# A Mamba and feed-forward block on one core: the state's last column is copied by GpSimd instead of ScalarE, with a new static order for all engines

### What is the reference?

```python
def step(state, xs):                       # one row in time
    d_t, B_t, C_t, u_t = xs
    dA = jnp.exp(d_t[..., None] * A)
    state = dA * state + (d_t * u_t)[..., None] * B_t[:, None, :]
    y_t = jnp.einsum('bdn,bn->bd', state, C_t)
    return (state, y_t)
...
y = jnp.swapaxes(ys, 0, 1) + u * D_param
y = y * jax.nn.silu(gate)
return y @ W_out.T
...
h = jax.nn.silu(gate) * up                 # feed-forward, on the same xn
out = jnp.einsum('bsm,hm->bsh', h, W_down)
...
x = x + attn(xn) + ffn(xn)
```

### What does the change do?

In the 128 steps of the first chunks, `times_c` on GpSimd now begins with the copy to `state`, waits for that copy by the same semaphore as before, and then multiplies. `keep` on ScalarE is gone. The places in `SLOT` and the choice of PSUM banks in `BANK_OF` are new throughout; three of the tables are shown cut short.

```diff
-FIRST, LAST = -513, 8406
+FIRST, LAST = -513, 8409
...
-    "soft.add": (-28, 65, 641, 1185, 1668, 2177, 2689, 3265, 3729, 4209, 4705, 5313, 5825, 6241, 6785, 7441,),
+    "soft.add": (-28, 81, 657, 1169, 1681, 2161, 2689, 3249, 3729, 4209, 4737, 5297, 5809, 6257, 6769, 7409,),
...
-    "DN.a": (1009, 1010, 1905, 1906, 3225, 3226, 4065, 4066, 5393, 5394, 6209, 6210, 7313, 7314, 7961, 7962,),
+    "DN.a": (1017, 1018, 1913, 1914, 3225, 3226, 4065, 4066, 5377, 5378, 6145, 6146, 7297, 7298, 7929, 7930,),
...
-    "DTT": (1, 2, 2, 0,),
+    "DTT": (1, 1, 1, 2,),
...
             def times_c(s):
                 c, p, n, k = step(s)
                 pool.wait_ge(s_scan[0], s + 1)
                 pool.wait_ge(s_scan[1], s + 1)
                 if c % 2 == 0:
+                    pool.tensor_copy(state[:, Q * p:Q * p + Q, n:n + 1], unit[:, s % UNITS, :, T - 1:T]).then_inc(s_keep, 1)
                     pool.wait_ge(s_keep, kept(c, p, n))
                 pool.wait_ge(s_crow[s % CROWS], rounds(s, CROWS))
                 pool.tensor_tensor(unit[:, s % UNITS], unit[:, s % UNITS],
                                    crow[:, s % CROWS].unsqueeze(1).broadcast_to([P, Q, T]), ALU.mult).then_inc(s_c, 1)
...
-            def keep(s):
-                c, p, n, k = step(s)
-                if c % 2 == 0:
-                    act.wait_ge(s_scan[0], s + 1)
-                    act.wait_ge(s_scan[1], s + 1)
-                    act.copy(state[:, Q * p:Q * p + Q, n:n + 1], unit[:, s % UNITS, :, T - 1:T]).then_inc(s_keep, 1)
...
-                if not late and 0 <= s - 1 < STEPS:
-                    keep(s - 1)
                 if not late and 0 <= s < STEPS:
                     decay(s, 1)
                     load_rows(s)
```

More of the change, by code:

```diff
@@ L36 @@
 TICK = 16
-FIRST, LAST = -513, 8406
+FIRST, LAST = -513, 8409
 SLOT = {
[6 rows of a table removed]
-    "DN.a": (1009, 1010, 1905, 1906, 3225, 3226, 4065, 4066, 5393, 5394, 6209, 6210, 7313, 7314, 7961, 7962,),
-    "DTT": (-108, 1574, 3621, 5732,),
-    "DTT.e": (-102, 1570, 3617, 5731,),
[7 rows of a table removed]
[L57 to L62, removed]
[6 rows of a table added]
+    "DN.a": (1017, 1018, 1913, 1914, 3225, 3226, 4065, 4066, 5377, 5378, 6145, 6146, 7297, 7298, 7929, 7930,),
+    "DTT": (-108, 1574, 3621, 5732,),
+    "DTT.e": (-102, 1570, 3617, 5730,),
[7 rows of a table added]
+    "GT.g": (-20, 81, 449, 657, 1201, 1281, 1561, 1633, 1937, 2001, 2681, 2754, 3265, 3361, 3601, 3729, 4113, 4193, 4753, 4826,
+        5026, 5441, 5713, 5817, 6225, 6273, 6833, 6913, 6977, 7481, 7617, 8202,),
+    "GT.t": (-31, 65, 449, 641, 1187, 1281, 1553, 1633, 1937, 1985, 2674, 2754, 3265, 3361, 3585, 3713, 4097, 4193, 4738, 4833,
+        5025, 5441, 5697, 5809, 6209, 6273, 6817, 6913, 6977, 7473, 7617, 8197,),
+    "HD": (-465, -198, 1409, 3521,),
+    "LN.r": (-479, -211, 2337, 4385,),
@@ L63 @@
     "LN.s": (-513, -505, -497, -489, -291, -275, -248, -220, 1465, 1497, 1593, 1625, 3513, 3609, 3673, 3705,),
-    "LN.x": (-465, -460, -455, -449, -198, -189, -184, -178, 2369, 2385, 2386, 2401, 4417, 4433, 4434, 4449,),
-    "SSM": (-207, -200, -194, -187, -181, -174, -168, -161, 1505, 1506, 1507, 1508, 1509, 1510, 1537, 1538, 3521, 3553, 3554,
-        3555, 3556, 3557, 3558, 3559, 5634, 5635, 5636, 5637, 5638, 5665, 5666, 5667,),
+    "LN.x": (-465, -460, -455, -449, -198, -189, -184, -178, 2385, 2386, 2401, 2417, 4433, 4434, 4449, 4465,),
@@ L67 @@
+    "SSM": (-207, -200, -194, -187, -181, -174, -168, -161, 1474, 1475, 1505, 1506, 1507, 1508, 1537, 1538, 3521, 3553, 3554,
+        3555, 3556, 3557, 3558, 3559, 5633, 5634, 5635, 5636, 5637, 5638, 5665, 5666,),
     "SSM.n": (1537, 3585, 5697,),
-    "SSM.q": (-152, 1513, 3537, 5649,),
-    "SSM.r": (-145, 1506, 3546, 5658,),
-    "SSM.w": (-148, 1505, 3545, 5657,),
[6 rows of a table removed]
-    "UP.h": (-112, -110, -102, -7, 58, 129, 161, 217, 353, 385, 481, 545, 609, 673, 849, 1041, 1049, 1156, 1217, 1268, 1273,
[5 rows of a table removed]
@@ L83 @@
-    "UP.t": (-140, -127, -113, -27, 33, 81, 145, 161, 225, 257, 433, 497, 593, 658, 833, 1025, 1041, 1153, 1217, 1265, 1281,
[5 rows of a table removed]
-    "UP.v": (-118, -115, -107, -15, 57, 121, 153, 185, 345, 377, 475, 537, 603, 665, 833, 1025, 1042, 1154, 1209, 1266, 1270,
[18 rows of a table removed]
-    "UT.c": (-390, -365, -339, -314, -289, -266, -235, -207, 209, 401, 529, 689, 1137, 1249, 1345, 1409, 2561, 2626, 2737,
-        2817, 2897, 3297, 3393, 3457, 4609, 4705, 4785, 4881, 4929, 5073, 5489, 5537,),
-    "UT.t": (-358, -333, -307, -277, -252, -223, -192, -173, 321, 489, 625, 769, 1185, 1282, 1379, 1442, 2610, 2674, 2769,
-        2851, 2961, 3330, 3426, 3490, 4642, 4740, 4833, 4914, 5009, 5154, 5522, 5571,),
@@ L112 @@
-    "UT.u": (-351, -325, -300, -268, -242, -214, -185, -168, 354, 505, 641, 793, 1201, 1274, 1378, 1434, 2609, 2682, 2769,
-        2850, 2969, 3329, 3418, 3482, 4641, 4737, 4825, 4913, 5017, 5177, 5522, 5569,),
-    "WD": (-427, -402,),
-    "WE": (8278, 8291, 8303, 8316, 8328, 8341, 8353, 8366,),
-    "WE.a": (8289, 8314, 8339, 8364,),
[3 rows of a table removed]
-    "WO.a": (2337, 2338, 2521, 2522, 4369, 4370, 4545, 4546, 6401, 6402, 6657, 6658,),
-    "WP": (8001, 8002, 8003, 8004, 8005, 8006, 8081, 8082, 8083, 8084, 8085, 8086,),
@@ L122 @@
-    "WP.a": (8065, 8066, 8187, 8191,),
-    "XH": (-418, 1571, 3761, 5905,),
-    "XH.l": (-378, -370, -362, -354, 1665, 1666, 1667, 1873, 3873, 3889, 3905, 3921, 5921, 5937, 5953, 5969,),
-    "XT": (-442, -439, -435, -430, 97, 99, 129, 131, 2401, 2433, 2465, 2467, 4450, 4481, 4513, 4545,),
-    "XT.e": (-437, -433, -429, -423, 98, 113, 129, 146, 2433, 2449, 2481, 2497, 4481, 4513, 4545, 4561,),
-    "YB": (593, 641, 1090, 1153, 1697, 1699, 2145, 2146, 2627, 2689, 3169, 3234, 3650, 3682, 4193, 4194, 4705, 4707, 5249,
-        5313, 5698, 5700, 6241, 6242, 6753, 6785, 7362, 7409, 7746, 7777, 8263, 8266,),
@@ L129 @@
-    "YB.y": (593, 602, 1073, 1137, 1665, 1681, 2161, 2162, 2625, 2657, 3153, 3217, 3633, 3665, 4194, 4195, 4689, 4690, 5233,
[3 rows of a table removed]
-    "Z.e": (-83, -71, 1, 2, 545, 577, 1057, 1121, 1601, 1602, 2113, 2145, 2593, 2611, 3105, 3185, 3634, 3665, 4130, 4163, 4641,
-        4643, 5201, 5249, 5745, 5761, 6177, 6209, 6690, 6737, 7345, 7377,),
-    "du1": (-33, 81, 657, 1201, 1681, 2193, 2705, 3281, 3745, 4225, 4721, 5329, 5841, 6257, 6801, 7457,),
-    "soft": (-64, 34, 609, 1154, 1649, 2161, 2641, 3201, 3681, 4194, 4673, 5281, 5793, 6227, 6754, 7393,),
@@ L137 @@
-    "soft.add": (-28, 65, 641, 1185, 1668, 2177, 2689, 3265, 3729, 4209, 4705, 5313, 5825, 6241, 6785, 7441,),
-    "ud": (-344, -319, 82, 97, 657, 659, 1089, 1105, 1681, 1697, 2193, 2209, 2689, 2690, 3137, 3153, 3649, 3650, 4226, 4241,
-        4738, 4739, 5185, 5186, 5681, 5697, 6258, 6273, 6786, 6801, 7265, 7266,),
-    "y.e": (561, 578, 1058, 1059, 1633, 1634, 2114, 2129, 2609, 2625, 3089, 3090, 3620, 3633, 4161, 4162, 4657, 4658, 5137,
-        5153, 5650, 5665, 6225, 6226, 6722, 6723, 7201, 7217, 7713, 7714, 8235, 8239,),
+    "SSM.q": (-152, 1513, 3537, 5633,),
@@ new lines @@
+    "SSM.r": (-145, 1506, 3546, 5650,),
+    "SSM.w": (-148, 1505, 3545, 5649,),
[6 rows of a table added]
+    "UP.h": (-112, -110, -102, -7, 58, 97, 161, 217, 353, 385, 482, 513, 603, 689, 833, 1041, 1057, 1141, 1171, 1244, 1265,
[5 rows of a table added]
+    "UP.t": (-140, -127, -113, -27, 33, 81, 129, 161, 209, 241, 385, 489, 545, 673, 817, 1025, 1041, 1137, 1154, 1249, 1250,
[5 rows of a table added]
+    "UP.v": (-118, -115, -107, -15, 57, 89, 153, 185, 345, 377, 474, 505, 601, 674, 825, 1025, 1049, 1139, 1169, 1242, 1250,
[18 rows of a table added]
+    "UT.c": (-390, -365, -339, -314, -289, -266, -235, -207, 193, 369, 529, 689, 1121, 1217, 1329, 1377, 2561, 2625, 2721,
+        2801, 2881, 3313, 3393, 3457, 4657, 4706, 4801, 4881, 4945, 5057, 5473, 5537,),
@@ new lines @@
+    "UT.t": (-358, -333, -307, -277, -252, -223, -192, -173, 321, 490, 674, 769, 1169, 1251, 1362, 1426, 2642, 2658, 2753,
+        2834, 2961, 3345, 3427, 3490, 4707, 4721, 4835, 4914, 5009, 5154, 5506, 5570,),
+    "UT.u": (-351, -325, -300, -268, -242, -214, -185, -168, 321, 481, 673, 769, 1170, 1249, 1361, 1425, 2642, 2657, 2753,
+        2833, 2961, 3345, 3425, 3482, 4707, 4729, 4833, 4913, 5009, 5169, 5498, 5561,),
+    "WD": (-427, -402,),
+    "WE": (8281, 8294, 8306, 8319, 8331, 8344, 8356, 8369,),
@@ new lines @@
+    "WE.a": (8268, 8293, 8318, 8343,),
[3 rows of a table added]
+    "WO.a": (2305, 2306, 2529, 2530, 4353, 4354, 4601, 4602, 6465, 6466, 6769, 6770,),
+    "WP": (7969, 7970, 7971, 7972, 7973, 7974, 8065, 8066, 8067, 8068, 8069, 8070,),
+    "WP.a": (8033, 8034, 8153, 8154,),
+    "XH": (-418, 1571, 3761, 5873,),
+    "XH.l": (-378, -370, -362, -354, 1841, 1857, 1873, 1889, 3889, 3905, 3921, 3937, 5937, 5953, 5969, 5985,),
+    "XT": (-442, -439, -435, -430, 97, 129, 130, 132, 2402, 2433, 2465, 2497, 4450, 4482, 4513, 4545,),
@@ new lines @@
```

(21 more changed lines are left out.)

### What did one profiled run look like?

How to read it: one execution, slowest core, us unless ns; L and a number is a source line. 1 busy time by engine, 2 the same in 40 slices (tenths; PEclk the granted TensorE clock), 3 DMA queues, 4 the chain that set the end, 5 groups by cost and what they waited for, 6 DMA issues and landing times.

```text
span 1139.9 us, 18875 instructions
## 1 busy us (share of the span) xinstructions
PE 1073.8 (94%) x5768; PEld 705.9 (62%) x5768; DVE 1012.5 (89%) x1300; ACT 647.2 (57%) x1149; POOL 1015.5 (89%) x625
## 2 busy tenths in 40 slices
PE   7789799999998999999899999899989999999997
PEld 4356555667565556667656566566765667667654
DVE  4558999999898899999989899989988898999993
ACT  4267474756656574564837575474665546465441
POOL 5139999988999997997999998899899999999992
PEclk9899899999999999999999999999999999999999
DMA  6457548555776775855576876675567787777784
GB/s 255 141 163 242 177 164 287 193 180 190 226 236 203 283 237 191 265 184 166 191 250 206 282 243 185 196 255 189 176 204 249 237 253 241 259 230 216 237 279 128
DMA packets 131684, 247.67 MB, mean 217 GB/s; under 512 B 15456, under 2 KB 15584, under 8 KB 130560
## 3 DMA queue, kind: packets, MB, share of 16 engines
q10 hardware_dynamic: 72576, 132.15, 36.9%
q1 hardware_dynamic: 59008, 114.32, 29.8%
HBM read 238.28 MB, written 8.13 MB: 216 GB/s over the span
## 4 chain that ended last, share of the span: by engine, by line
PE 34%; POOL 5%; DVE 4%; issue 4%; ACT 4%; DMA 1%; ACTq 1%; POOLq 0%; DVEq 0%; SPq 0%
PE pS L990 8%; PE pY L909 7%; PE pS L938 7%; PE pS L978 6%; POOL unit L476 3%; PE pS L1002 3%; DVE unit L755 2%; POOL unit L467 2%; PE pS L949 1%; ACT pA L579 1%; DVE unit L745 1%; ACTq L602 1%; DMA crow<-c_rows 1%; PE pS L1011 0%; ACT L676 0%
## 5 line engine op out<-in xcount | busy, mean ns | idle before, releaser
L476 POOL TENSOR_TENSOR unit<-unit,crow 128x1024 f32<-128x1024 f32 x256 | 605.3, 2365 | 44.1 <-ACT state L587 23.7
L579 ACT ACTIVATE pA<-delta,amat 128x512 f32<-128x512 f32 x512 | 352.5, 691 | 233.3 <-DVE unit L755 224.8
L755 DVE TENSOR_TENSOR_SCAN unit<-pA,state,unit 128x512 f32<-128x512 f32 x256 | 320.9, 1275 | 19.2 <-POOL unit L467 9.2
L755 DVE TENSOR_TENSOR_SCAN unit<-pA,unit 128x512 f32<-128x512 f32 x256 | 305.9, 1214 | 31.8 <-ACT pA L579 17.8
L467 POOL TENSOR_TENSOR unit<-du,brow 128x512 f32<-128x512 f32 x256 | 327.5, 1279 | 0.1
L909 PEld LDWEIGHTS pY<-ident,unit 128*128 128x128 f32 x2048 | 235.3, 142 | 114.4 <-POOL unit L476 59.8
L909 PE MATMUL pY<-ident,unit 128*128 128x128 f32 x2048 | 272.6, 276 | 22.2 <-POOL unit L476 21.4
L938 PE MATMUL pS<-xnT,win 128*128 128x512 f32 x512 | 245.1, 609 | 15.4 <-issue 12.0
L978 PE MATMUL pS<-xhi,wgu 128*128 128x256 f16 x896 | 202.2, 274 | 9.3 <-DVE gs L802 3.7
L990 PE MATMUL pS<-wd,hf 128*128 128x512 f32 x448 | 206.8, 598 | 0.7 <-DVE hf L856 0.6
L978 PE MATMUL pS<-xlo,wgu 128*128 128x256 f16 x896 | 202.2, 274 | 0.0
(11 more groups left out here) (94 smaller groups left out, 790.4 us busy)
## 6 DMA issues: line engine op xcount, KB each, us to landing
brow<-b_rows ACTq DMA_DIRECT2D x252, 256.0 KB, 3.9
crow<-c_rows ACTq DMA_DIRECT2D x252, 256.0 KB, 4.5
wgu<-w_gu SPq DMA_DIRECT2D x112, 256.0 KB, 4.5
wd<-wdn_rows SPq DMA_DIRECT2D x112, 256.0 KB, 4.6
wd<-w_out SPq DMA_DIRECT2D x68, 256.0 KB, 4.8
win<-w_in SPq DMA_DIRECT2D x64, 256.0 KB, 5.3
acc<-x SPq DMA_DIRECT2D x4, 1024.0 KB, 7.4
xin<-x SPq DMA_DIRECT2D x3, 1024.0 KB, 7.6
```

The lines of the kernel that those rows point to most:

```text
L476: pool.tensor_tensor(unit[:, s % UNITS], unit[:, s % UNITS], crow[:, s % CROWS].unsqueeze(1).broadcast_to([P, Q, T]), ALU.mult).then_inc(s ...
L579: act.activation(pA[j][:], delta[:, k % 2, j], ACT.Exp, scale=amat[:, Q * p + j, n:n + 1]).then_inc(s_exp[j], 1)
L755: dve.tensor_tensor_scan(unit[:, s % UNITS, j], pA[j][:], unit[:, s % UNITS, j], first, ALU.mult, ALU.add).then_inc(s_scan[j], 1)
```

### How long did it take before?

| what | value |
|---|---|
| time, median of 3 runs | 1139.91 us (1139.1 to 1142.42) |
| the profiled execution's own time, and its span | 1141.78 us, 1139.9 us |
| TensorE matmul busy | 1073.8 us (94%) |
| GpSimd (POOL) busy | 1015.5 us (89%) |
| VectorE (DVE) busy | 1012.5 us (89%) |
| ScalarE (ACT) busy | 647.2 us (57%) |
| chunk 0, 84 to 336 us: TensorE, GpSimd busy | 237.71, 242.32 us of 252 |
| chunk 1, 336 to 606 us: TensorE, GpSimd busy | 256.28, 254.56 us of 270 |
| chunk 2, 606 to 872 us: TensorE, GpSimd busy | 256.89, 250.28 us of 266 |
| chunk 3, 872 to 1120 us: TensorE, GpSimd busy | 243.88, 241.73 us of 248 |

### What was expected?

GpSimd bounds long stretches of the first chunks, TensorE others. 36 us of copies less 24 us of waits gives +12 us, nearer +20 if a third remain, less up to 5 from the order: 1153 us, range 1136 to 1167.

### What happened to the run time?

The kernel now needs 1.4% more time.

The changed kernel took 1154.9 us (median of 4 runs, 1153.54 to 1156.88) against 1139.51 us before in the same runs: a ratio of 1.0136, 95% interval 1.0107 to 1.0166. It is slower. The profiled execution had a span of 1155.1 us, 15.2 us more than before; its mean granted TensorE clock was 0.982 of full speed, against 0.981 before, so the clock is not what changed.

A forecast was written before the change was run, and what follows sets the result against it.

The forecast's parts named there:

- GpSimd sets the pace in long stretches of the first chunks: First chunks of both sequences: GpSimd nearly full, an input of 1.28 us and a product of 2.36 us following without gaps.
- TensorE sets the pace in the other stretches: Outside the stretches where GpSimd is full, TensorE, busy for 94% of the span, was taken to set the pace.
- the copy adds 0.28 us a step, 36 us of GpSimd time: GpSimd's list in chunks 0 and 2: one more instruction, 128 times, at 0.28 us a step, 36 us in all.
- the small overlap with the input: GpSimd's product started before the preceding input's record ended; waiting for its own engine's copy was to lose this.
- removing the wait for ScalarE's copy gives 24 us at best, 16 if a third turns into waits for the scans: GpSimd's 23.7 us of waiting for ScalarE's copy goes: sum +12 us if all goes, nearer +20 if a third stays.
- the new order gives back up to 5 us: Where TensorE sets the pace, the new order moves its work into GpSimd's lengthened steps; 5 us allowed.
- The prediction's way of counting: GpSimd time added by the copies, 36 us, less GpSimd's removed waits, 24 us at best: +12 us, or nearer +20.
- The way to the other side: Freed ScalarE delivers earlier, TensorE's gaps close, copies fall into GpSimd's idle time: near 1129 us; faster by over 0.3%: chance 0.16.

### Why was the prediction right?

The main cause of the loss is shown: the copy lengthens GpSimd's list in steps where GpSimd is already full, from 3.55 to 3.80 us, by more than the removed wait was worth. With the new order kept and only the copy given back to ScalarE, the kernel took 1.0004 of the time before (0.9982 to 1.0025); with the old order and only the copy moved, 1.0161 (1.013 to 1.0191); the whole change took 1.0136.

**That GpSimd sets the pace in long stretches of the first chunks: right.** Moving the copy to GpSimd made the span 13.4 us longer in the new order, 11.7 us of it in the two chunks with the copy (the first halves of the two sequences), and 19.2 us longer in the old order, 16.2 us of it there. A second copy on GpSimd alone cost another 17 us, give or take 5, for 22 us of added GpSimd time. That TensorE sets the pace in the other stretches was tested by no run.

**That the copy adds 0.28 us a step, 36 us of GpSimd time: nearly right as GpSimd's time, too large as a cost.** The full step went from 3.55 to 3.80 us, about 0.25 us, 32 us in all; the small overlap with the input, which the prediction counted as lost, passed to the copy. Against a kernel in the same order that leaves the copy out (its second halves start from zeros), the copy on GpSimd cost 25.1 us. Not all 128 steps are full: GpSimd's waits in these two chunks were 19.4 us without the copy and 11.5 us with it, and those 8 us took in part of the 32; 32 - 8 = 24.

**That removing the wait for ScalarE's copy gives 24 us at best, 16 if a third turns into waits for the scans: about right for the move, too large for the removal alone.** In the new order ScalarE's copy stood for 29.1 us of GpSimd's waiting. A kernel without any copy was only 11.7 us shorter in span, since 19.4 us of waiting for the scans came in its place: in most of the steps that had waited, the scans ended less than 0.9 us before the product could start. With the copy on GpSimd the longer steps took in part of this too, and 11.5 us of waiting for the scans were left, so that 17.6 us of waiting went. Whoever reads a total by releaser reads the last of several waits, and taking one away gives only the distance to the next.

**That the new order gives back up to 5 us: not shown.** With ScalarE's copy it gave nothing that can be measured (1.0004). With GpSimd's copy the two orders stood at 1.0136 and 1.0161 with overlapping intervals.

The prediction's way of counting holds: GpSimd time added, less GpSimd waits that go. In the new order it gives 32 - 17.6 = 14.4 us, measured 13.4 us of span or 15 us by the ratios; in the old order, where the waits fell from 23.7 to 10.5 us, it gives 32 - 13.2 = 18.8 us, measured 18 us by the ratio. The size was in part luck: the forecast of 13 us was 36 less 16 to 24, less up to 5 from the order, and a GpSimd term 4 us too large stood against 5 us from the order that no run shows.

**The way to the other side, a freed ScalarE and copies that fall into GpSimd's idle time, ending near 1129 us: half of it is real.** Without any copy the ratio was 0.9909, which is 1129 us on the scale of the first measurement; the prediction gave no sum for its figure, so that the two agree is chance. Freeing ScalarE gives that, nearly all of it as GpSimd's shorter waits (29.1 to 19.4 us), but only 8 of the 32 us of copies fell into GpSimd's idle time.

### What carries over to other kernels?

Moving a small operation off a lightly loaded engine pays only if the engine that takes it has idle time in those very steps. Here ScalarE was busy for 57% and GpSimd for 89% of the span, but before the change GpSimd did not wait at all in some 100 of the 128 steps in question. A wait's total by releaser can be far more than its removal gives; here 29.1 us of it were worth 11.7 us. The new static order did not make up for the work added to an engine that was full there.

### What was not expected of the hardware?

A GpSimd copy of 2 columns on 128 partitions took 0.18 to 0.24 us (median 0.19), one of 24 columns 0.21 us in the kernel before; with the product's wait for it, the small copy made a full step 0.25 us longer. Two copies without a wait between them started 0.12 us apart, though each record lasts 0.18 to 0.20 us, while the product that waits for a single copy started 0.26 to 0.29 us after that copy's start; a second copy so lengthened the step by 0.17 us, not 0.25 us. The Trainium skill, in "GPSIMD Engine Reference", section "Instruction dispatch", says that completion holds back what waits on an instruction's semaphore and not the next GpSimd instruction; these starts agree.
